# The cross-attention keys and values moved from the middle of the kernel to its opening, and the mask tables ahead of everything on ScalarE

### Which function is being tuned?

```python
# _L0: attention of x over ctx_1024, a sigmoid gate, a norm
memory_proj = einsum('bme,de->bmd', ctx_1024, W_mem)
...
x = rmsnorm(x + gate * memory_context)
# _L1: x is (32, 64, 256), encoder_outputs = ctx_1024 is (32, 64, 128)
x = rms_norm(hidden_states, ln_in_w)
mixed = where(vm, x @ v_qkv, x @ l_qkv)          # two experts, picked per token
...                                              # rotary, causal attention, 16 heads
hidden_states = residual + where(vm, ctx @ v_dense, ctx @ l_dense)
ci = rms_norm(hidden_states, ln_post_cross_w)
cq = heads(ci @ cq_w, 16, 8)
ckv = encoder_outputs @ ckv_w                    # needs only the input context
ck, cv = split(ckv, 2, axis=-1)
cctx = sdpa(cq, ck, cv, causal=False)
hidden_states = hidden_states + cctx @ cdense_w
mi = rms_norm(hidden_states, ln_post_attn_w)
v_out = silu(mi @ v_gate) * (mi @ v_up) @ v_down # and l_out in the same way
hidden_states = hidden_states + where(vm, v_out, l_out)
```

### What does the change do?

`w_ckv` gets a transfer of its own, after the fourth weight chunk. `ctx_kv` runs in the opening in the place of three idle products, with keys and values side by side in one PSUM bank. ScalarE copies that bank once to SBUF (`kv_raw`), where the mask tables used to be made; GpSimd makes the four key blocks from there, and VectorE the value blocks, ahead of `context(0, 0)`. The mask tables are made first on ScalarE, before the first product is copied out. The buffer `kv_raw` is new; nothing is computed differently. Declarations and the host's packing of the weights are cut.

```diff
@@ -63,7 +63,8 @@
         gu_hi, gu_lo = sb("gu_hi", [P, KD * E * GU], F32R), sb("gu_lo", [P, KD * E * GU], F32R)
         down_hi, down_lo = sb("down_hi", [P, UNITS, E * D], F32R), sb("down_lo", [P, FULL, E * D], F32R)
         stage = sb("stage", [P, RING, STAGE])
-        w_late = sb("w_late", [P, 2 * C + KD * C + D])
+        w_late, w_ckv = sb("w_late", [P, KD * C + D]), sb("w_ckv", [P, 2 * C])
+        kv_raw = sb("kv_raw", [P, 2 * TOK])
         gxf = sb("gxf", [P, KD * D + FIXED])
         dense_hi, dense_lo = sb("dense_hi", [P, KD, E * D], F32R), sb("dense_lo", [P, KD, E * D], F32R)
 
@@ -159,7 +158,7 @@
 
 
         SC0, P0T, GM, XT, Q0 = SC(0, 0), SC(0, 1), SC(1, 0), SC(1, 1), H(1)
-        CK, CV = SC(0, 0), SC(0, 1)
+        KV = SC(1, 0)
 
         def tile(t):
             return slice(t * P, (t + 1) * P)
@@ -270,6 +269,7 @@
             load_chunk(1)
             load_chunk(2)
             load_chunk(3)
+            sp.dma_start(w_ckv[:, :], a["w_ckv"]).then_inc(ckv_in, 16)
             load_chunk(4)
             sp.dma_start(norm0[:, :], a["norm0"]).then_inc(norm0_in, 16)
             load_chunk(5)
@@ -310,11 +310,9 @@
                                ACT.Square, scale=float(D) ** -0.5,
                                accum_out=mean_sq[:, n, t:t + 1]).then_inc(sq_r[n], 1)
 
-            def ck_blocks():
-                act.wait_ge(ck_mm, 1)
-                for m in range(4):
-                    last = copy(ckblk[:, m, :], ps[:, CK, 0:TOK], consts[:, 2 + m:3 + m])
-                last.then_inc(ck_r, 1)
+            def kv_out():
+                act.wait_ge(ckv_mm, 1)
+                copy(kv_raw[:, :], ps[:, KV, :]).then_inc(kv_r, 1)
 
             def q0_out():
                 act.wait_ge(q0_mm, 1)
@@ -474,6 +472,7 @@
                 copy(hi, turned).then_inc(h_hi_r, 1)
 
             act.preload_act_table(ACT.Exp)
+            mask_tables()
             wmt_out()
             bias_high()
             q0_out()
@@ -492,7 +491,7 @@
             gate(1)
             squares_f(0)
             trig_out()
-            mask_tables()
+            kv_out()
             fused_v(1)
             squares_g(0)
             split_ft(1)
@@ -522,7 +521,6 @@
             ctx_t_out(1)
             split_chunk(6)
             x2_t_out(0)
-            ck_blocks()
             cq_out(0)
             split_chunk(9)
             squares_x2(0)
@@ -721,8 +719,9 @@
                 last.then_inc(ctx_r[k], 1)
 
             def cv_blocks():
-                dve.wait_ge(ck_mm, 1)
-                cv = ps[:, CV, 0:TOK].rearrange("p (t h e c) -> p t h e c", t=NT, h=PAIRS, e=2)
+                dve.wait_ge(kv_r, 1)
+                dve.wait_ge(zeroed, 2)
+                cv = kv_raw[:, TOK:].rearrange("p (t h e c) -> p t h e c", t=NT, h=PAIRS, e=2)
                 for b in range(2):
                     for e in range(2):
                         last = dve.tensor_copy(cvblk[64 * e:64 * e + 64, :, b, :, e * CHD:(e + 1) * CHD],
@@ -808,12 +807,12 @@
             highest(0, 0, 1)
             highest(1, 0, 0)
             highest(1, 0, 1)
+            cv_blocks()
             context(0, 0)
             ctx_t_low(0)
             context(1, 0)
             add_dense(0)
             ctx_t_low(1)
-            cv_blocks()
             add_dense(1)
             highest(0, 1, 0)
             highest(0, 1, 1)
@@ -887,6 +886,13 @@
                 pool.memset(vblk[:, :, :, :, :], 0.0)
                 pool.memset(cvblk[:, :, :, :, :], 0.0).then_inc(zeroed, 1)
 
+            def ck_blocks():
+                pool.wait_ge(kv_r, 1)
+                pool.wait_ge(gxf_in, 16)
+                for m in range(4):
+                    last = pool.tensor_scalar(ckblk[:, m, :], kv_raw[:, 0:TOK], consts[:, 2 + m:3 + m], None, ALU.mult)
+                last.then_inc(ck_r, 1)
+
             def qkv_scales():
                 pool.wait_ge(gxf_in, 16)
                 pool.tensor_tensor(qkv_scale[:, :], ln[:, 0, :], ln[:, 2, :], ALU.mult).then_inc(scale_r, 1)
@@ -905,6 +911,7 @@
             root(0, 0)
             root_both(0)
             root_both(1)
+            ck_blocks()
             split_lo(4)
             root(0, 1)
             split_lo(5)
@@ -1059,12 +1066,13 @@
                 mm(ps[:, G(t), :], am[:, tile(t)], w_ctx, False, True).then_inc(mcz_mm, 1)
 
             def ctx_kv():
-                pe.wait_ge(late_in, 16)
-                pe.wait_ge(pv_mm[0], 1)
-                mm(ps[:, CK, 0:TOK], w_ckv[:, 0:C], c_t[:, :])
+                pe.wait_ge(ckv_in, 16)
+                pe.wait_ge(gm_r, 1)
+                mm(ps[:, KV, 0:TOK], w_ckv[:, 0:C], c_t[:, :])
                 for t in range(NT):
-                    last = mm(ps[:, CV, t * P:(t + 1) * P], c_t[:, tile(t)], w_ckv[:, C:2 * C])
-                last.then_inc(ck_mm, 1)
+                    at = TOK + t * P
+                    last = mm(ps[:, KV, at:at + P], c_t[:, tile(t)], w_ckv[:, C:2 * C])
+                last.then_inc(ckv_mm, 1)
 
             def by_expert_t(t, e, bank):
                 for k in range(KD):
@@ -1324,9 +1332,7 @@
             x_tok(1)
             warm_gate()
             gate_bias(1)
-            warm_gate()
-            warm_gate()
-            warm_gate()
+            ctx_kv()
             fused_t(0)
             context_gate(1)
             qkv_high(0, 0)
@@ -1363,7 +1369,6 @@
             warm_probs(1, 0)
             warm_probs(1, 0)
             context_t(1)
-            ctx_kv()
             cross_input_t(0)
             dense(1)
             cross_q(0)
...
```

More of the change, by code:

```diff
@@ L132, in build_program @@
         w_ctx = w_l0[:, KD * D:]
-        at_cq, at_cdense = 2 * C, 2 * C + KD * C
-        w_ckv, w_cq = w_late[:, 0:2 * C], w_late[:, at_cq:at_cdense]
-        w_cdense = w_late[:, at_cdense:]
+        w_cq, w_cdense = w_late[:, 0:KD * C], w_late[:, KD * C:]
         def SC(t, c):
@@ L212, in down_chunk @@
             return DOWN_CHUNK + (n // 2 if n < FULL else (FULL + 1) // 2)
-        xw_in, c_in, gxf_in, gate_m_in, b_in, norm0_in, late_in = (
-            sem(n) for n in "xw_in c_in gxf_in gate_m_in b_in norm0_in late_in".split())
+        xw_in, c_in, gxf_in, gate_m_in, b_in, norm0_in, late_in, ckv_in = (
+            sem(n) for n in "xw_in c_in gxf_in gate_m_in b_in norm0_in late_in ckv_in".split())
         ident_set, causal_set, wmt_mm, wmt_r, ctok_mm, ctok_r, xt_mm = (
@@ L225, in build_program @@
             sem(n) for n in "mask_set is1 pick_v picks half_r".split())
-        ck_mm, ck_r, cv_r = sem("ck_mm"), sem("ck_r"), sem("cv_r")
+        ckv_mm, kv_r, ck_r, cv_r = sem("ckv_mm"), sem("kv_r"), sem("ck_r"), sem("cv_r")
         norm_half_r, out_factor_r = sem("norm_half_r"), sem("out_factor_r")
@@ L1437 @@
     w_dense = by_k(np.concatenate([v[f"L1_xattn_{e}_dense"] for e in experts], axis=1))
-    w_late = np.concatenate([v["L1_xattn_ckv_w"], by_k(v["L1_xattn_cq_w"]), v["L1_xattn_cdense_w"]], axis=1)
+    w_late = np.concatenate([by_k(v["L1_xattn_cq_w"]), v["L1_xattn_cdense_w"]], axis=1)
     w_gu = np.zeros((P, KD * E * GU), np.float32)
@@ L1475 @@
     shared = {
-        "w_gate_m": w_gate_m, "w_late": w_late, "w_dense": w_dense, "w_qkv": w_qkv, "w_gu": w_gu, "w_down": by_k(downs[:FULL * P]),
+        "w_gate_m": w_gate_m, "w_late": w_late, "w_ckv": v["L1_xattn_ckv_w"], "w_dense": w_dense, "w_qkv": w_qkv, "w_gu": w_gu, "w_down": by_k(downs[:FULL * P]),
         "w_down_left": w_left, "b_gate": v["L0_xattn_b_gate"].reshape(1, D),
```

### What does the profiler show before the change?

How to read it: one execution, slowest core, us unless ns; L and a number is a source line. 1 busy time by engine, 2 the same in 40 slices (tenths; PEclk the granted TensorE clock), 3 DMA queues, 4 the chain that set the end, 5 groups by cost and what they waited for, 6 DMA issues and landing times.

```text
span 82.4 us, 1644 instructions; the slowest of 8 cores (80.9 to 82.4 us)
## 1 busy us (share of the span) xinstructions
PE 76.7 (93%) x617; PEld 62.0 (75%) x617; DVE 42.5 (52%) x118; ACT 48.5 (59%) x117; POOL 30.2 (37%) x36
## 2 busy tenths in 40 slices
PE   3999999999999899999987999999999999999960
PEld 3997775767978678878845697688898788877950
DVE  2002996699698976046955442242429054741720
ACT  6025438486999867859998768941996122801000
POOL 3700000002303940006808996399389930000000
PEclk9999999999999999999999999999999999999999
DMA  0968999703994023000000087741200000000011
GB/s 0 287 116 278 308 297 291 292 14 88 275 404 193 4 56 127 0 0 0 0 8 0 4 251 179 215 171 17 110 0 0 0 0 0 0 8 0 15 48 64
DMA packets 3321, 8.48 MB, mean 103 GB/s; under 512 B 369, under 2 KB 882, under 8 KB 3314
## 3 DMA queue, kind: packets, MB, share of 16 engines
q1 hardware_dynamic: 3314, 8.38, 32.7%
HBM read 8.12 MB, written 0.26 MB: 102 GB/s over the span
## 4 chain that ended last, share of the span: by engine, by line
PE 74%; ACT 9%; DMA 8%; DVE 3%; SPq 2%; issue 1%; DVEq 0%
PE ps L930 62%; DMA w_l<-in_w_gate_m 8%; PE ps L1171 5%; ACT gu_hi L294 3%; PE ps L1072 3%; ACT ckblk L294 2%; DVE top L707 2%; PE ps L1261 2%; ACT ctx_hi L294 1%; DVE kblk L702 1%; ACT sm L422 1%; DVE y L590 1%; ACT t_hi L294 1%; SPq L265 1%; ACT res L294 0%
## 5 line engine op out<-in xcount | busy, mean ns | idle before, releaser
L850 POOL TENSOR_TENSOR gu_lo<-stage,gu_hi 128x1024 fp32r<-128x1024 f32 (+1 forms) x6 | 12.8, 2146 | 8.1 <-ACT gu_hi L294 8.1
L930 PE MATMUL ps<-idle 128*128 128x256 f32 x33 | 9.5, 403 | 1.4 <-DVE idle L593 1.4
L930 PE MATMUL ps<-gu_hi,t_hi 128*128 128x512 f32 (+1 forms) x24 | 9.4, 391 | 0.1
L930 PE MATMUL ps<-gu_lo,t_hi 128*128 128x512 f32 (+1 forms) x24 | 8.9, 371 | 0.0
L854 POOL TENSOR_TENSOR rms<-mean_sq,minus_half 128x1 f32<-128x1 f32 x6 | 3.4, 559 | 14.3 <-ACT sm L309 9.9
L930 PEld LDWEIGHTS ps<-idle 128*128 128x128 f32 x33 | 6.8, 263 | 2.3 <-DVE idle L593 1.4
L707 DVE TENSOR_REDUCE top<-ps 128x8 fp32r<-128x512 f32 x8 | 5.2, 687 | 3.2 <-PE ps L930 3.2
L850 POOL TENSOR_TENSOR down_lo<-stage,down_hi 128x1024 fp32r<-128x1024 f32 (+1 forms) x3 | 6.0, 2030 | 1.5 <-ACT down_hi L294 1.5
L930 PE MATMUL ps<-gu_hi,t_lo 128*128 128x512 f32 (+1 forms) x24 | 6.0, 371 | 0.0
L930 PE MATMUL ps<-down_hi,h_hi 128*128 128x256 f32 (+1 forms) x18 | 5.8, 329 | 0.0
L930 PE MATMUL ps<-qkv_hi,t_hi 128*128 128x512 f32 (+1 forms) x16 | 5.7, 357 | 0.0
(11 more groups left out here) (177 smaller groups left out, 184.1 us busy)
## 6 DMA issues: line engine op xcount, KB each, us to landing
stage<-in_w_gu SPq DMA_DIRECT2D x4, 512.0 KB, 6.0
stage<-in_w_qkv SPq DMA_DIRECT2D x4, 384.0 KB, 8.7
stage<-in_w_down SPq DMA_DIRECT2D x2, 512.0 KB, 4.0
stage<-in_w_gu SPq DMA_DIRECT2D x2, 352.0 KB, 3.4
stage<-in_w_dense SPq DMA_DIRECT2D x1, 512.0 KB, 10.0
xw<-in_xw SPq DMA_DIRECT2D x1, 384.0 KB, 3.5
w_late<-in_w_late SPq DMA_DIRECT2D x1, 384.0 KB, 6.0
gxf<-in_gxf SPq DMA_DIRECT2D x1, 314.0 KB, 6.3
```

The costliest lines, as they stand in the source:

```text
L850: pool.tensor_tensor(lo, stage[0:rows, n % RING, 0:cols], f32(hi), ALU.subtract).then_inc(w_lo_r[n % RING], 1)
L930: return pe.matmul(o, lhs, rhs, start=start, stop=stop, skip_group_check=True)
```

### What were the times without the change?

| | |
|---|---|
| time, median of 3 | 84.32 us |
| the profiled execution's own span, slowest core | 82.4 us (80.9 to 82.4 over the cores) |
| PE busy | 76.7 us (93%) |
| ACT busy | 48.5 us (59%) |
| DVE busy | 42.5 us (52%) |
| POOL busy | 30.2 us (37%) |
| chain that ended last | PE 74%, ACT 9%, DMA 8%, DVE 3% |
| of that chain, ACT ckblk<-ps | 2% |
| mean granted TensorE clock | 0.997 to 1.000 |

### What happened to the run time?

The kernel needs nearly the same time, 0.43% more.

The kernel after takes 84.73 us in the median (20 runs) against 84.4 us for the kernel before beside it (20 runs). The ratio is 1.0043, with a 95% interval of 1.0026 to 1.0059: 0.36 us slower, a small loss that is clear of the noise. The ratio leaves out slow executions, in which a core ran at a lower granted clock (one of the 20 after, at 86.33 us), so it isn't quite 84.73 / 84.4. The profiled execution has a span of 83.1 us on its slowest core (82.0 to 83.1 us over the cores; before 80.9 to 82.4 us).

The account below looks back on a forecast made before the run. The prediction took the opening and the qkv stage to be bound by TensorE. It summed +0.3 us in the opening and -0.1 us in the middle to +0.2 us, predicting 84.5 us, range 83.7 to 85.2 us.

Parts of the forecast that it names:

- The middle gives nothing: Old place of cross keys and values: 0.9 us of TensorE and 1.5 us of ScalarE turn idle, gaining 0 to 0.1 us.
- The strongest way I had named to the other side: Transposes and query copy are truly held by the old work; cross stage starts 1 us earlier, giving 83.3 us.
- The opening costs its extra TensorE time: Opening: 0.88 us of products replace idle ones of 0.59 us, delaying transposes, ScalarE's rounding and qkv products by 0.3 us.
- No gap behind in which to regain it: After the opening, TensorE has no gap in which to regain the 0.3 us delay.
- Transfer, copy and GpSimd blocks hidden: The 128 KB transfer, ScalarE's 0.6 us copy and GpSimd's key blocks, before a wait of 8 us, should all be hidden.
- The sum: Whole kernel: +0.3 us in the opening less 0.1 us in the middle makes +0.2 us.
- the case held likeliest: Kernel time within 1% of before, chance 0.73; faster by over 1% had 0.13, slower by over 1% 0.14.

### Why the prediction held, and where a term of it was off

The main cause of the outcome: in the opening the key and value products hold TensorE for 0.98 us where three idle products took 0.59 us, and the 0.9 us of TensorE and 1.5 us of ScalarE that left the middle were already hidden. With the change in place but three idle products again instead of the real ones in the opening, the interval from the first gate product to the first output operation on VectorE (median of the eight cores) was 67.36 us, against 67.40 us before the change and 67.72 us after it. That one substitution takes back the whole loss in this interval; in the time it leaves 0.08 us (ratio 1.0009, 0.9983 to 1.0034), and over all executions the mean of the cores' spans is 82.08 us against 81.94 us for the kernel before beside it. So some 0.1 us may lie ahead of the first gate product, which the interval doesn't see; no run shows what makes it.

**The middle gives nothing: right.** The forecast was a gain of 0 to 0.1 us, although the chain of waits named the key-block copies on ScalarE. Before, their end and the end of TensorE's query product fell together to within 0.13 us (42.14 and 42.01 us), and the query copy behind both had already started at 42.05 us. A chain that follows only the last arrival can name only one of two. The copy starts 0.65 us behind the start of that product both before and after, so the copies cost it nothing. After the change the query copy shows an idle time of 1.36 us ahead of it, released by TensorE, and the time from the residual sum to that copy is 3.37 us both before and after. The transposes ahead of it show 0.69 us of idle, released by VectorE's residual. The strongest way I had named to the other side, a cross stage that starts 1 us earlier, did not come: the stretch from the first transposes to the first cross scores is 26.21 us with the old work in it and 26.21 us with that work gone and idle products in the opening.

**The opening costs its extra TensorE time: right in mechanism, a term sized too small.** The forecast was 0.88 - 0.59 = 0.29 us; measured were 7.19 - 6.80 = 0.39 us. The 0.88 us was read in the middle of the kernel, where the weights of the first product were loaded while the transposes before it ran. In the opening load and product begin together. The kernel before in the middle (core 0), then the kernel after in the opening (core 7):

```profile
38.77 0.30 PEld L930 LDWEIGHTS ps<-c_t,w_late 128*128 128x128 f32 x2
38.88 0.60 PE L930 MATMUL ps<-c_t,w_late 128*128 128x256 f32 x2
...
16.00 0.30 PEld L937 LDWEIGHTS ps<-c_t,w_ckv 128*128 128x128 f32 x2
16.00 0.70 PE L937 MATMUL ps<-c_t,w_ckv 128*128 128x256 f32 x2
```

The first pair takes 0.54 us to the next product where it took 0.43 us in the middle. With the key and value products made twice in the opening, the second set, whose loads ran ahead again, took 0.88 us. That a load which doesn't run ahead costs 0.1 us shows within one kernel too. Before the change the gate products' load came with its product on core 0 and 0.12 us ahead of it on core 1:

```profile
9.36 0.73 PEld L930 LDWEIGHTS ps<-w_l,xw 128*128 128x128 f32 x4 [0.46 <-DMA w_l<-in_w_gate_m]
9.37 1.13 PE L930 MATMUL ps<-w_l,xw 128*128 128x256 f32 x4 [0.15 <-DMA w_l<-in_w_gate_m]
...
7.91 0.74 PEld L930 LDWEIGHTS ps<-w_l,xw 128*128 128x128 f32 x4
8.03 1.02 PE L930 MATMUL ps<-w_l,xw 128*128 128x256 f32 x4
```

The four take 1.13 and 1.02 us, and the opening behind is 6.80 us on the first core and 6.70 us on the second. Both kinds of core are in the profile of each kernel here, with the shorter opening each time where the load ran ahead. The Trainium skill describes that loading ahead, in "TensorE: Matmul & The Clock Gate", section "Step-by-step: what each phase is for": TensorE may pull a weight load ahead of products in flight. The trace agrees for the middle; for the opening it shows a load that was not ahead. It stood behind a one-row bias product, and no run here tells whether that is why.

**No gap behind in which to regain it: right but for 0.07 us.** The stretch from the first transposes to the first cross scores shrank from 26.21 to 26.14 us, and did so in each kernel with the longer opening, and not in the one with idle products. The gain is made early: the transposes of the second masked tile come 4.17 us behind those of the first before the change (16.17 to 20.34 us) and 4.11 us behind them after (16.98 to 21.09 us). So it is not a gain of the emptied place in the middle; which wait in these 4 us takes it in stays open. A second set of the key and value products in the opening moved the first output operation by 0.86 us of its 0.88 us.

**Transfer, copy and GpSimd blocks hidden: right on seven cores of eight in the profiled execution, and for GpSimd with less room than I wrote.** The run with idle products in the place of the real ones has all of them and is not slower than before within its interval (1.0009, 0.9983 to 1.0034). The key blocks took GpSimd 3.65 us, from 26.28 to 29.93 us, and the low part of the dense weights behind them started at 29.90 us instead of 26.91 us. I had counted on the idle stretch of 8.1 us behind and had not priced them; 5.8 us of it are left. On core 1 the products waited for their weights (below).

**The sum.** Forecast +0.2 us (0.3 - 0.1), measured +0.32 us in the interval and +0.36 us in the time (ratio 1.0043, 1.0026 to 1.0059). The difference is the opening's term, 0.1 us too small, and the middle's, where I had put 0.1 us and 0.07 us came, from another place. The loss lies within 1%, the case held likeliest, and the interval of the ratio shows that it is a loss and no tie.

### What carries over to other kernels?

When two engines reach a point at nearly the same moment, the chain of waits names one, and removing its work frees no more than the time until the other (nothing here, of 1.5 us of copies); before moving work away, read when every other input of that point is ready. A filler product is not free space of the size of what replaces it: price the replacement by start-to-start distances, in the place where it will stand, and ask what it holds up there. A share of the chain that falls need not be time won: here ScalarE's fell from 9% to 2% and nothing was gained. Where the start of a kernel scatters by a microsecond with the landing of weights, an interval between two events behind it resolves 0.1 us that the time doesn't, if cores of the same kind are compared; what lies ahead of it has to be watched apart.

### What did the runs show of the hardware that was not expected?

**For one scaling GpSimd took 2.6 times as long as VectorE.** The key blocks are 128x256 f32 times a column. The group of that buffer in the trace of the kernel after (minimum, median and maximum in ns), and VectorE's operation of the same form and size, the masked tile:

```profile
L893 POOL TENSOR_SCALAR ckblk<-kv_raw,gxf x4: 922/924/943, 26.3 to 29.0; 128x256 f32<-128x256 f32 x4
...
16.10 0.35 DVE L664 TENSOR_SCALAR masked<-f,pick 128x256 f32<-128x256 f32 x1
```

That is 0.92 us against 0.35 us. It isn't all a fixed cost of the instruction: GpSimd's TENSOR_SCALAR operations on a single column (128x1) took 0.23 to 0.26 us in the same trace, so by an estimate the other 255 columns took it 0.66 us or more, 2.6 ns each. The Trainium skill's "GPSIMD Engine Reference", section "4.1 Engine selection", puts one-input work on GpSimd at roughly line rate. The measurement differs from it for this form, and decides here.

**A transfer issued at 5.2 us landed just in time on seven cores, and a little late on one.** On core 1 of the kernel after the weights took 9.8 us from issue to landing, and TensorE stood for them:

```profile
15.12 0.30 PEld L937 LDWEIGHTS ps<-c_t,w_ckv 128*128 128x128 f32 x2 [0.39 <-DMA w_ckv<-in_w_ckv]
15.13 0.70 PE L937 MATMUL ps<-c_t,w_ckv 128*128 128x256 f32 x2 [0.18 <-DMA w_ckv<-in_w_ckv]
```

Its interval is the longest of the eight, 67.88 us against a median of 67.72 us. The other cores' transfers took 8.7 to 10.0 us and none of them shows a wait. Here it took an early start and a slow transfer together: core 4 starts its gate product as early (8.75 us, core 1 8.76 us), but its transfer took 8.7 us; core 5's took 10.0 us, but it starts at 9.25 us. Core 1's span of 82.2 us did not set the time of this execution, so the wait was no part of the loss in it. In the kernel with the products made twice, two of the eight cores waited for this transfer, up to 0.3 us.
